# A decoder layer on one core: the layer norm's deviation and the rounding of tokens given to GpSimd

## The chip, the cores and the metric

The kernel runs on one core of one Trainium2 chip. The metric is the device time of one execution in microseconds: the median of three runs of the kernel before was 274.95 us (274.36 to 274.95).

## The reference

One post-norm decoder layer over 8 sequences of 128 tokens with 128 features, float32:

- `x = layernorm(x + self_attention(x))`, 16 heads of 8, with a learned relative position bias;
- `x = layernorm(x + cross_attention(x, ctx))`, 16 heads, causal mask;
- `x = layernorm(x + moe(x))`: a router gives 64 sigmoid scores to each token, adds a correction bias, keeps 4 of 8 groups of experts by the sum of each group's two best scores, takes the 8 best experts of those, and weighs their outputs by the normalised scores times 2.5. An expert is `square(relu(x @ up)) @ down` with 64 inner columns. A shared expert of 256 inner columns is added.

`layernorm(x)` is `(x - mean) / sqrt(var + 1e-5)`. The change touches how `1 / sqrt(var + 1e-5)` and one rounded copy of the tokens are made.

## The kernel before

**Tiling.** A unit is four heads of one sequence: a tile of 128 queries by 4 x 128 keys that fills one PSUM bank. Each attention has 8 sequences x 4 units = 32 units; the two attentions are the 64 steps `STAGES` of one software pipeline. B counts the sequences of both attentions: B = 0 to 7 is self attention, B = 8 to 15 cross attention, in which b = B - 8 is the sequence. Every engine goes through its own copy of the loop `for s in range(STEPS)`, and the order inside a step is written out by hand; nothing but semaphores holds one engine to another.

**One step.** TensorE makes the scores of unit s (`scores`), VectorE the negative maxima (`maxima`, L1309 or L1315; in the first half of the cross attention it subtracts them too for every other unit, L1311), ScalarE the exponentials (`exps`, L1066 or four instructions at L1071), TensorE transposes the probabilities two steps later (L843), VectorE or ScalarE copies them out of PSUM (L1322, L1080), and TensorE multiplies them with the values (L853).

**The end of a sequence.** Some steps after its last unit, a sequence passes a chain: ScalarE copies the head outputs out (step 4B + 6, L1086), TensorE turns them (L870), VectorE divides by the softmax's sum (L1330, L1331), TensorE turns and projects (L878, L883), VectorE adds the residual and makes mean and variance (`residual`, step 4B + 10, L1341 to L1343, counted by `mom_ready`), ScalarE makes the deviation (step 4B + 11) as `exp(-0.5 * ln(var + eps))` in two one-column instructions (`log_variance` L1098, `deviation` L1104, counted by `rstd_ready`), VectorE normalises (`layer_norm`, step 4B + 12, L1348), TensorE turns the tokens (L890) and ScalarE copies them out of PSUM (`tokens_out`, step 4B + 13). For the cross attention `tokens_out` copies twice: rounded to the matmul's type as `x2_hi` (L1115) and in full as `x2_t` (L1116), counted by `xt_out`. GpSimd subtracts the two to get `x2_lo` (`tokens_low`, L659). The experts' matmuls use both parts.

**The routing** is made for two sequences at a time, `BATCHES` q = 0 to 3. In q = 0 and q = 1, which run inside the cross attention (from steps 51 and 59), GpSimd and VectorE take turns: GpSimd `r_one` (L669), VectorE reciprocal (L1370), GpSimd `biased` (L671), VectorE the groups' best (L1383 to L1399), GpSimd `masked` (L676), VectorE the chosen experts (L1413 to L1420), GpSimd `weight` (L681), VectorE sum and reciprocal (L1431 to L1435), GpSimd `comb` (L685), ScalarE logarithm and two exponentials for a square root (`first_roots`, L1144 to L1147), GpSimd the root (L690 to L692). These are all of `route_share(q)` on GpSimd. Each hand-over is a wait: VectorE stands in its own order at L1370 until `r_one` is there, and at L1413 until `masked` is. GpSimd's order before is `tokens_low(0)`, `tokens_low(1)`, `route_share(0)`, `tokens_low(2)`, `tokens_low(3)`, `route_share(1)`.

**The experts.** From step 65 on, a unit k of the experts is an up projection, ReLU times root on VectorE (L1470), a square twice on ScalarE (L1162, L1163), their difference on GpSimd (L706) and the down projection; 68 units, the first 34 for sequences 0 to 3. TensorE may start them only after `turn_weights(0)` (L913), which waits for the roots of q = 0 and q = 1 (`root_made`). The routing of q = 2 and 3 runs on VectorE alone, between the experts' units. `tokens_low(4)` to `tokens_low(7)` stand on GpSimd before its unit k = 16.

Of the kernel before, what the change touches and what calls it, by code (L numbers as in the profile page):

```python
# [16 lines left out]
ALU = mybir.AluOpType  # L17
# [3 lines left out]
NB, L, D = 8, 128, 128  # L21
# [16 lines left out]
HB = 4  # L38
# [21 lines left out]
GATHERED, BACK, TURN, PROJ, LOG, NORM, TOKENS, USE = 6, 8, 9, 10, 11, 12, 13, 14  # L60
# [21 lines left out]
def at_step(s, offset):  # L82

    B, rest = divmod(s - offset, NG)
    return B if rest == 0 and 0 <= B < 2 * NB else None
# [70 lines left out]
    return U % 4 != 3 if U < NU else U % 4 == 0 and U < STAGES - 3 * NG  # L156


def shifted_by_vector(U):

    return NU <= U < NU + 4 * NG and U % 2 == 1
# [13 lines left out]
def decoder_layer(nc, x, ctx_in, qkv_w, qkv_b, proj_w, proj_b, rel_emb, wq, wk, wv, wo,  # L175
                  router_w, corr, up_w, down_w, sh_up, sh_down, out):
    with ExitStack() as ctx:
        def sb(name, shape, dt=F32):
            return ctx.enter_context(nc.sbuf_tensor(name, shape, dt))

        def sem(name):
            return ctx.enter_context(nc.semaphore(name))
# [19 lines left out]
        x2_hi = sb("x2_hi", [128, NB * L], F32R)  # L202
# [73 lines left out]
        ln_var = sb("ln_var", [128, 2, 1])  # L276
        rstd = sb("rstd", [128, 2, 1])
        eps_col = sb("eps_col", [128, 1])
        x1_tok = x2_tok = x_tok
        x2_t = x_t  # L280

# [120 lines left out]
        ot_out = sem("ot_out")  # L402
        ont_out = sem("ont_out")
        rstd_ready = sem("rstd_ready")
        xt_out = sem("xt_out")
        qc_out = sem("qc_out")
        logit_exp = sem("logit_exp")
# [15 lines left out]
        def first_root_tiles(q):  # L423

            seqs = BATCHES[q][0]
            if q < 2:
                at = slice(seqs[0] % HB, seqs[0] % HB + len(seqs))
                return root0[:, at, :], root_inv[:, at, :]
            at = 2 * len(seqs) * E * (q - 2)
            return tuple(ps[BX][:, at + n * len(seqs) * E:at + (n + 1) * len(seqs) * E]  # L430
                         .rearrange("p (n e) -> p n e", e=E) for n in range(2))
# [142 lines left out]
        def _(pool):  # L574
            chain = [0]

            def link(ins):
# [21 lines left out]
            link(nc.gpsimd.memset(causal[:, :], 0.0))  # L599
            nc.gpsimd.affine_select(out=causal[:, :], in_=causal[:, :], compare_op=ALU.is_ge, fill=CAUSAL,  # L600
                                    base=0, pattern=[[-1, L]], channel_multiplier=1).then_inc(consts_made, 1)
            nc.gpsimd.memset(eps_col[:, :], EPS).then_inc(consts_made, 1)

            nc.gpsimd.memset(gscore[:, :, 8:16], -3.0e38).then_inc(consts_made, 1)
            nc.gpsimd.memset(glist[:, :, TOPG:8], -3.0e38).then_inc(consts_made, 1)
# [24 lines left out]
            for B in range(2 * NB):  # L630
                if 0 <= B - 3 < NB:
                    b = B - 3
# [23 lines left out]
            def tokens_low(b):  # L656
                cols = slice(b * L, (b + 1) * L)
                pool.wait_ge(xt_out, NB + b + 1)
                nc.gpsimd.tensor_tensor(x2_lo[:, cols], x2_t[:, cols], x2_hi[:, cols],  # L659
                                        ALU.subtract).then_inc(x2_split, 1)  # L660

            def route_share(q):

                seqs = BATCHES[q][0]
                size = len(seqs)
                at = slice(seqs[0], seqs[0] + size)
                pool.wait_ge(logit_exp, seqs[-1] + 1)
                pool.wait_ge(ld["corr"], 16)
                nc.gpsimd.tensor_scalar(r_one[:, at, :], r_exp[:, at, :], 1.0, None, ALU.add).then_inc(one_made, 1)  # L669
                pool.wait_ge(sig_made, q + 1)  # L670
                nc.gpsimd.tensor_tensor(biased[:, at, :], score[:, at, :],  # L671
                                        corr_row[:, :].unsqueeze(1).broadcast_to([128, size, E]), ALU.add)\
                    .then_inc(biased_made, 1)
                pool.wait_ge(keep_made, q + 1)
                pool.wait_ge(biased_made, q + 1)
                nc.gpsimd.tensor_tensor(masked[:, at, :].rearrange("p n (g e) -> p (n g) e", g=EG),  # L676
                                        biased[:, at, :].rearrange("p n (g e) -> p (n g) e", g=EG),
                                        gkeep[:, at, :].rearrange("p n g -> p (n g)").unsqueeze(2)
                                        .broadcast_to([128, size * EG, ES]), ALU.mult).then_inc(masked_made, 1)
                pool.wait_ge(chosen_made, q + 1)  # L680
                nc.gpsimd.tensor_tensor(weight[:, at, :], score[:, at, :], chosen[:, at, :], ALU.mult)\  # L681
                    .then_inc(weight_made, 1)
                pool.wait_ge(wrec_made, q + 1)
                pool.wait_ge(weight_made, q + 1)
                nc.gpsimd.tensor_tensor(comb[:, at, :], weight[:, at, :],  # L685
                                        wrec[:, at].unsqueeze(2).broadcast_to([128, size, E]), ALU.mult)\
                    .then_inc(comb_made, 1)
                base, inverse = first_root_tiles(q)
                pool.wait_ge(root_newton, q + 1)
                link(nc.gpsimd.tensor_tensor(root_sum[:, at, :], comb[:, at, :], inverse, ALU.mult))  # L690
                link(nc.gpsimd.tensor_tensor(inverse, root_sum[:, at, :], base, ALU.add))
                nc.gpsimd.tensor_tensor(root[:, at, :], inverse, chosen[:, at, :], ALU.mult).then_inc(root_made, 1)  # L692

            for q in range(2):
                for b in BATCHES[q][0]:
                    tokens_low(b)
                route_share(q)

            for k in range(2 * CH):
                if k == REST2:  # L700
                    for b in range(HB, NB):
                        tokens_low(b)
                pool.wait_ge(hi_ready, k + 1)
                if k >= R:
                    pool.wait_ge(down_done, k - R + 1)
                nc.gpsimd.tensor_tensor(unit_lo[:, k % R], unit[:, k % 3], unit_hi[:, k % R],  # L706
                                        ALU.subtract).then_inc(lo_ready, 1)
# [302 lines left out]
        def _(act):  # L1010
# [95 lines left out]
            def tokens_out(B):  # L1106
                act.wait_ge(xt_ready, B + 1)
                b = B % NB
                if 2 <= B < NB:
                    act.wait_ge(q_ready, B - 1)  # L1110
                if B == NB:
                    act.wait_ge(task_done, len(TASKS))
                dst = x1_t[:, b % 2, :] if B < NB else x2_t[:, b * L:(b + 1) * L]
                if B >= NB:
                    nc.scalar.copy(x2_hi[:, b * L:(b + 1) * L], ps[BM][:, 0:D])  # L1115
                nc.scalar.copy(dst, ps[BM][:, 0:D]).then_inc(xt_out, 1)  # L1116

# [56 lines left out]
            for s in range(STEPS):  # L1174
                k = s - MOE0
                if at_step(s, TURN) is not None:
                    turned_out(at_step(s, TURN))
                if at_step(s, TOKENS) is not None:
                    tokens_out(at_step(s, TOKENS))
                if s - 1 in CT:  # L1180
                    weights_out(CT.index(s - 1))
                if at_step(s, USE) is not None:
                    queries_out(at_step(s, USE))
                if s in ROOTS_AT:
                    first_roots(ROOTS_AT.index(s))
                if at_step(s, GATHERED) is not None:
                    outputs_out(at_step(s, GATHERED))
                if at_step(s, LOG) is not None:
                    log_variance(at_step(s, LOG))
                if 0 <= s - LT < STAGES and not probs_by_vector(s - LT):  # L1190
                    probs_out(s - LT)
                if at_step(s, LOG) is not None:
                    deviation(at_step(s, LOG))
                if s < STAGES:
                    exps(s)
                if 0 <= k < 2 * CH:
                    squares(k)
                if 0 <= k + 1 - NSH < EARLY:
                    root_out(k + 1 - NSH)
                if k == CH + LD:  # L1200
                    y_copy(0)
                if k == CH + LD + 5:
                    y_deviation(0)
# [15 lines left out]
        def _(dve):  # L1219
            chain = [0]  # L1220

            def link(ins):
                chain[0] += 1
                ins.then_inc(v_chain, 1)
                dve.wait_ge(v_chain, chain[0])
# [117 lines left out]
                nc.vector.bn_aggr(moments[:, B % 2, :], stats[:, B % 2, :]).then_inc(mom_ready, 1)  # L1343

            def layer_norm(B):
                dve.wait_ge(rstd_ready, B + 1)
                dst = (x1_tok if B < NB else x2_tok)[:, B % NB, :]
                nc.vector.scalar_tensor_tensor(dst, res[:, B % 2, :], moments[:, B % 2, 0:1],  # L1348
                                               rstd[:, B % 2, :].broadcast_to([128, D]),
                                               ALU.subtract, ALU.mult).then_inc(x_norm, 1)  # L1350
# [213 lines left out]
```

## Time and profile before

| what | value |
| --- | --- |
| median of three runs | 274.95 us |
| the profiled execution, its own time | 276.57 us |
| its span | 274.8 us |
| granted clock of TensorE, mean | 0.996 |
| TensorE busy | 255.9 us (93%) |
| VectorE busy | 197.8 us (72%) |
| ScalarE busy | 215.6 us (78%) |
| GpSimd busy | 149.3 us (54%) |

The span is the part of the execution in which instructions run; 1.8 us of the profiled execution's own time lie around it. Busy shares are means over stages that have different limits, so the stretches of the cross attention (about 108 to 164 us) and the experts (from about 164 us) have to be read apart. Records of VectorE and ScalarE overlap their successor's, because an instruction starts while the one before is still writing: the distance from start to start is what an instruction occupies, the length is its latency.

### The profile page before, as it was taken

To read this page: it belongs to the slowest core of one execution; us is meant where nothing else is said; L and a number is where in the kernel's file an instruction comes from. 1 tells how busy PE (TensorE), PEld (TensorE's weight loads), DVE (VectorE), ACT (ScalarE), POOL (GpSimd) and SP (SyncE) were. 2 spreads that over 40 slices of the span, in tenths; PEclk is the share of its full clock that TensorE was granted. 3 is DMA by queue.
4 is the path that set the end of the run, shared out by engine and by line. 5 is a ranking of instruction groups with operands and counts; after the bars stand their busy time and mean duration, and the time that the engine had idled before them with its cause. 6 is when DMAs were issued, how large, how long until landed. Compare 5 with 4: busy or idle time off the path is not lost.

```text
span 274.8 us, 6025 instructions
## 1 busy us (share of the span) xinstructions
PE 255.9 (93%) x1929; PEld 203.7 (74%) x1929; DVE 197.8 (72%) x542; ACT 215.6 (78%) x573; POOL 149.3 (54%) x153
## 2 busy tenths in 40 slices
PE   6989999999997999999988989899998999999991
PEld 5579999688886876777665655678886888788860
DVE  2598746678888889999886953788994556855524
ACT  7562660798986988999999997688897887698861
POOL 4009000854529575110205034588998998699982
PEclk9999999999999999999999999999999999999998
DMA  5719430297976656333310003998590997498201
GB/s 126 163 29 375 150 90 0 84 215 239 298 156 183 189 173 182 96 99 105 99 47 4 1 2 92 242 239 213 170 212 23 212 232 181 144 227 198 72 0 38
DMA packets 52547, 38.47 MB, mean 140 GB/s; under 512 B 15842, under 2 KB 43172, under 8 KB 52516
## 3 DMA queue, kind: packets, MB, share of 16 engines
q1 hardware_dynamic: 52516, 38.09, 52.7%
q8 instruction: 15, 0.25, 0.4%
q14 instruction: 16, 0.13, 0.2%
HBM read 31.00 MB, written 7.08 MB: 139 GB/s over the span
## 4 chain that ended last, share of the span: by engine, by line
PE 71%; DVE 11%; ACT 6%; issue 5%; POOL 4%; DMA 1%; SPq 0%; DVEq 0%; ACTq 0%; POOLq 0%
PE bank L806 27%; PE bank L788 10%; PE bank L843 8%; PE bank L853 5%; PE bank L823 4%; PE bank L831 4%; ACT probs L1071 4%; POOL unit_lo L706 3%; DVE neg_max L1315 2%; PE bank L734 2%; PE bank L828 2%; DVE x_tok L1348 2%; PE bank L870 1%; PE bank L741 1%; DMA x_tok<-in_x 1%
## 5 line engine op out<-in xcount | busy, mean ns | idle before, releaser
L706 POOL TENSOR_TENSOR unit_lo<-unit,unit_hi 128x512 fp32r<-128x512 f32 x68 | 86.6, 1295 | 14.4 <-ACT unit_hi L1163 13.5
L1071 ACT ACTIVATE probs<-bank,neg_max 128x128 f32<-128x128 f32 x224 | 66.0, 429 | 1.2 <-DVE neg_max L1315 1.0
L1470 DVE SCALAR_TENSOR_TENSOR scaled<-bank,roots 128x512 f32<-128x512 f32 x64 | 43.8, 686 | 25.6 <-PE bank L806 22.8
L1162 ACT ACTIVATE unit<-scaled 128x512 f32<-128x512 f32 x68 | 42.9, 631 | 16.7 <-DVE scaled L1470 15.2
L1315 DVE TENSOR_REDUCE neg_max<-bank 128x4 f32<-128x512 f32 x56 | 38.3, 684 | 11.7 <-PE bank L831 11.3
L843 PE MATMUL bank<-ident,probs 128*128 128x128 f32 x256 | 39.4, 276 | 2.9 <-ACT probs L1071 2.8
L1163 ACT ACTIVATE unit_hi<-scaled 128x512 fp32r<-128x512 f32 x68 | 42.1, 618 | 0.0
L806 PE MATMUL bank<-unit_hi,w_parts 128*128 128x512 f32 x128 | 39.8, 392 | 0.0
L806 PE MATMUL bank<-x_hi,w_parts 128*128 128x512 f32 x128 | 39.8, 392 | 0.0
L843 PEld LDWEIGHTS bank<-ident,probs 128*128 128x128 f32 x256 | 29.5, 140 | 9.8 <-ACT probs L1071 7.3
L831 PE MATMUL bank<-k_bd,q_stk 128*128 128x512 f32 x64 | 33.9, 530 | 0.0
L788 PE MATMUL bank<-spread,rel_t 128*128 128x128 f32 x256 | 28.9, 275 | 0.0
L788 PEld LDWEIGHTS bank<-spread,rel_t 128*128 128x128 f32 x256 | 28.7, 192 | 0.1
L806 PEld LDWEIGHTS bank<-x_hi,w_parts 128*128 128x128 f32 x128 | 23.8, 188 | 6.3 <-DVE scaled L1473 0.8
L806 PEld LDWEIGHTS bank<-unit_hi,w_parts 128*128 128x128 f32 x128 | 23.7, 188 | 4.7
L806 PE MATMUL bank<-unit_lo,w_parts 128*128 128x512 f32 x64 | 25.2, 393 | 0.3 <-POOL unit_lo L706 0.3
L1080 ACT COPY probs_t<-bank 128x512 f32<-128x512 f32 x35 | 24.1, 688 | 1.5 <-PE bank L843 1.5
L806 PE MATMUL bank<-x_lo,w_parts 128*128 128x512 f32 x64 | 25.0, 390 | 0.0
L1270 DVE TENSOR_SCALAR spread<-q_t,head_mask 128x256 f32<-128x256 f32 x64 | 18.2, 364 | 3.8 <-PE bank L788 2.0
L1322 DVE COPY probs_t<-bank 128x512 f32<-128x512 f32 x29 | 19.8, 682 | 0.6 <-PE bank L843 0.6
L853 PE MATMUL bank<-probs_t,v_aug 128*9 128x128 f32 x512 | 20.0, 274 | 0.0
L823 PE MATMUL bank<-ident,pos 128*128 128x128 f32 x128 | 20.0, 279 | 0.0
(213 smaller groups left out, 423.2 us busy)
## 6 DMA issues: line engine op xcount, KB each, us to landing
roots<-root_dram SPq DMA_DIRECT2D x62, 256.0 KB, 5.1
q_stk<-q_dram SPq DMA_DIRECT2D x16, 128.0 KB, 3.3
k_bd<-k_dram SPq DMA_DIRECT2D x32, 64.0 KB, 2.6
incoming<-in_L_ffn_up_w SPq DMA_DIRECT2D x4, 512.0 KB, 5.4
incoming<-in_L_ffn_down_w SPq DMA_DIRECT2D x4, 512.0 KB, 4.2
q_stk<-qc_dram SPq DMA_DIRECT2D x16, 128.0 KB, 2.8
k_bd<-kc_dram SPq DMA_DIRECT2D x32, 64.0 KB, 2.3
k_dram<-k_hi SPq DMA_DIRECT2D x2, 512.0 KB, 3.4
```

The costliest lines, as they stand in the source:

```text
L706: nc.gpsimd.tensor_tensor(unit_lo[:, k % R], unit[:, k % 3], unit_hi[:, k % R], ALU.subtract).then_inc(lo_ready, 1)
L788: last = nc.tensor.matmul(bank_of(f"bias{n}")[:, m * 128:(m + 1) * 128], rel_t[:, L - 1 - i:2 * L - 1 - i], q_spread[:, i // 32 % 2, i % 3 ...
L806: ins = nc.tensor.matmul(bank, w[a], act[b], start=(first and n == 0), stop=(last and n == 2), skip_group_check=True)
L823: nc.tensor.matmul(bank[:, h4 * L:(h4 + 1) * L], pos[:, row, :], ident[:, :], start=(h4 == 0), stop=False, is_transpose=True, skip_group_c ...
L831: nc.tensor.matmul(bank[:, :], q_stk[r][:, g, :], k_bd[r][:, g].rearrange("p h j -> p (h j)"), start=False, stop=True, skip_group_check=Tr ...
L843: last = nc.tensor.transpose(ps[BP[U % 2]][:, h4 * L:(h4 + 1) * L], probs[:, U % 3, h4 * L:(h4 + 1) * L], ident[:, :])
L853: last = nc.tensor.matmul(ps[BO][32 * h4:32 * h4 + NV, g * L:(g + 1) * L], v_aug[:, B // NB, B % NB, head_of(g, h4), :], probs_t[:, U % 3, ...
L1071: last = nc.scalar.activation(probs[:, U % 3, h4 * L:(h4 + 1) * L], ps[BS[U % 3]][:, h4 * L:(h4 + 1) * L], ACT.Exp, bias=neg_max[:, U % 4, ...
L1162: nc.scalar.activation(unit[:, k % 3], scaled[:, k % 3], ACT.Square)
L1163: nc.scalar.activation(unit_hi[:, k % R], scaled[:, k % 3], ACT.Square).then_inc(hi_ready, 1)
L1315: nc.vector.tensor_reduce(neg_max[:, U % 4, :], s4, AX.X, ALU.max, negate=True)\
L1470: ins = nc.vector.scalar_tensor_tensor(scaled[:, k % 3], h, 0.0, roots[:, n % ROOT_RING, c % ROOTS], ALU.max, ALU.mult)
```

## The change

For B = 8 to 13 (six sequences of the cross attention) ScalarE no longer makes the deviation. GpSimd makes it in two one-column instructions, an addition of eps and a power with exponent -0.5, with a semaphore wait between them, and VectorE's `layer_norm` waits for that. For b = 0 to 4 ScalarE no longer copies the tokens rounded; GpSimd rounds them from `x2_t` ahead of its subtraction, with a wait between. `route_share` is cut into four functions, and GpSimd's order is written out anew: the six deviations and `tokens_low(0)` to `tokens_low(4)` stand between the parts of the routing. `tokens_low(4)` moves from GpSimd's unit k = 16 to this place.

```diff
+def deviation_by_pool(B):
+    return NB <= B < 2 * NB - 2
+def tokens_by_pool(b):
+    return b <= HB
...
+            link(nc.gpsimd.memset(minus_half[:, :], -0.5))
             nc.gpsimd.memset(eps_col[:, :], EPS).then_inc(consts_made, 1)
+            pool.wait_ge(consts_made, 2)
...
             def tokens_low(b):
                 cols = slice(b * L, (b + 1) * L)
                 pool.wait_ge(xt_out, NB + b + 1)
+                if tokens_by_pool(b):
+                    link(nc.gpsimd.tensor_copy(x2_hi[:, cols], x2_t[:, cols]))
                 nc.gpsimd.tensor_tensor(x2_lo[:, cols], x2_t[:, cols], x2_hi[:, cols],
                                         ALU.subtract).then_inc(x2_split, 1)
+            def deviation(B):
+                pool.wait_ge(mom_ready, B + 1)
+                link(nc.gpsimd.tensor_tensor(ln_var[:, B % 2], moments[:, B % 2, 1:2], eps_col[:, :], ALU.add))
+                nc.gpsimd.tensor_tensor(rstd[:, B % 2], ln_var[:, B % 2], minus_half[:, :], ALU.pow)\
+                    .then_inc(rstd_pooled, 1)
...
-            for q in range(2):
-                for b in BATCHES[q][0]:
-                    tokens_low(b)
-                route_share(q)
+            deviation(NB)
+            tokens_low(0)
+            deviation(NB + 1)
+            tokens_low(1)
+            deviation(NB + 2)
+            route_biased(0)
+            tokens_low(2)
+            deviation(NB + 3)
+            route_masked(0)
+            route_weighted(0)
+            route_root(0)
+            tokens_low(3)
+            deviation(NB + 4)
+            route_biased(1)
+            tokens_low(4)
+            deviation(NB + 5)
+            route_masked(1)
+            route_weighted(1)
+            route_root(1)
             for k in range(2 * CH):
                 if k == REST2:
-                    for b in range(HB, NB):
+                    for b in range(HB + 1, NB):
                         tokens_low(b)
...
-                if B >= NB:
+                if B >= NB and not tokens_by_pool(b):
                     nc.scalar.copy(x2_hi[:, b * L:(b + 1) * L], ps[BM][:, 0:D])
...
-                if at_step(s, LOG) is not None:
+                if at_step(s, LOG) is not None and not deviation_by_pool(at_step(s, LOG)):
                     log_variance(at_step(s, LOG))
...
-                if at_step(s, LOG) is not None:
+                if at_step(s, LOG) is not None and not deviation_by_pool(at_step(s, LOG)):
                     deviation(at_step(s, LOG))
...
             def layer_norm(B):
-                dve.wait_ge(rstd_ready, B + 1)
+                if deviation_by_pool(B):
+                    dve.wait_ge(rstd_pooled, B - NB + 1)
+                else:
+                    dve.wait_ge(rstd_ready, B + 1 - sum(deviation_by_pool(n) for n in range(B)))
```

## Rows read from the trace of the kernel before

**Rows 1.** By stretch: length, busy us (count) of five engines, granted clock, DMA share, GB/s.

```profile
120.00:130.00 10.00, 10.00 (x105) 7.43 (x104) 9.51 (x22) 9.61 (x33) 1.21 (x3) 1.00 0.35 96
134.50:148.00 13.50, 11.88 (x111) 7.91 (x109) 11.67 (x54) 13.24 (x49) 3.21 (x8) 1.00 0.15 41
148.00:161.00 13.00, 11.67 (x126) 8.26 (x125) 10.62 (x50) 13.00 (x49) 3.15 (x7) 1.00 0.00 1
194.00:207.00 13.00, 12.40 (x55) 9.90 (x53) 11.84 (x53) 11.72 (x24) 13.00 (x14) 1.00 0.67 173
```

**Rows 2.** Chain that ended last, 134 to 160 us: start, length, what.

```profile
134.86 0.62 DVE neg_max L1315
...
142.32 0.42 POOL masked L676
...
145.44 0.41 POOL comb L685
...
158.20 0.42 POOL masked L676
```

**Rows 3.** Timeline of TensorE: start, length, operation, [idle before, releaser].

```profile
164.37 0.62 PE L913 MATMUL bank<-ident,root 128*64 128x128 f32 x4 [0.47 <-POOL root L692]
```

**Rows 4.** Timeline of ScalarE, same columns, 135 to 140 us.

```profile
135.97 0.49 ACT L1098 ACTIVATE ln_var<-moments,eps_col 128x1 f32<-128x1 f32 x1
136.16 0.78 ACT L1080 COPY probs_t<-bank 128x512 f32<-128x512 f32 x1
136.62 0.42 ACT L1104 ACTIVATE rstd<-ln_var 128x1 f32<-128x1 f32 x1
136.73 1.35 ACT L1071 ACTIVATE probs<-bank,neg_max 128x128 f32<-128x128 f32 x4
...
139.35 0.57 ACT L1115 CAST x_hi<-bank 128x128 fp32r<-128x128 f32 x1
139.51 0.58 ACT L1116 COPY x_t<-bank 128x128 f32<-128x128 f32 x1
```

**Rows 5.** Timeline of VectorE, 122 to 152 us.

```profile
122.49 0.18 DVE L1343 BATCH_NORM_AGGREGATE moments<-stats 128x2 f32<-128x6 f32 x1
...
124.99 0.34 DVE L1348 SCALAR_TENSOR_TENSOR x_tok<-res,moments,rstd 128x128 f32<-128x128 f32 x1
...
134.68 0.18 DVE L1343 BATCH_NORM_AGGREGATE moments<-stats 128x2 f32<-128x6 f32 x1
...
135.52 0.95 DVE L1370 RECIPROCAL score<-r_one 128x128 f32<-128x128 f32 x1
...
142.00 0.18 DVE L1343 BATCH_NORM_AGGREGATE moments<-stats 128x2 f32<-128x6 f32 x1
142.10 0.14 DVE L1399 TENSOR_TENSOR gkeep<-grep,gscore 128x16 f32<-128x16 f32 x1
142.83 0.35 DVE L1413 MAX8 etop<-masked 128x8 f32<-128x64 f32 x2 [0.59 <-POOL masked L676]
...
149.96 0.18 DVE L1343 BATCH_NORM_AGGREGATE moments<-stats 128x2 f32<-128x6 f32 x1
...
151.41 0.94 DVE L1370 RECIPROCAL score<-r_one 128x128 f32<-128x128 f32 x1
```

**Rows 6.** Timeline of GpSimd, 134 to 151 us.

```profile
134.85 0.54 POOL L669 TENSOR_SCALAR r_one<-r_exp 128x128 f32<-128x128 f32 x1 [1.20 <-ACT r_exp L1129]
...
150.56 0.53 POOL L669 TENSOR_SCALAR r_one<-r_exp 128x128 f32<-128x128 f32 x1 [1.21 <-ACT r_exp L1129]
```

**Rows 7.** GpSimd's instructions by line: shapes, count, busy us, mean ns, idle.

```profile
L602 POOL MEMSET eps_col<- 128x1 f32 x1 | 0.1, 99 | 0.0
...
L659 POOL TENSOR_TENSOR x_lo<-x_t,x_hi 128x128 fp32r<-128x128 f32 x8 | 3.5, 459 | 10.2 <-ACT x_t L1116 10.1
...
L706 POOL TENSOR_TENSOR unit_lo<-unit,unit_hi 128x512 fp32r<-128x512 f32 x68 | 86.6, 1295 | 14.4 <-ACT unit_hi L1163 13.5
```

**Rows 8.** Waits, 134 to 166 us: us in total, times, longest.

```profile
PEld bank L843 <- ACT probs L1071: 5.0, 9, 1.1
```

More of the change, by code:

```diff
@@ L278, in decoder_layer @@
         eps_col = sb("eps_col", [128, 1])
+        minus_half = sb("minus_half", [128, 1])
         x1_tok = x2_tok = x_tok
@@ L404, in decoder_layer @@
         rstd_ready = sem("rstd_ready")
+        rstd_pooled = sem("rstd_pooled")
         xt_out = sem("xt_out")
@@ L658, in tokens_low, with seqs_at, route_biased @@
                 pool.wait_ge(xt_out, NB + b + 1)
+                if tokens_by_pool(b):
+                    link(nc.gpsimd.tensor_copy(x2_hi[:, cols], x2_t[:, cols]))
                 nc.gpsimd.tensor_tensor(x2_lo[:, cols], x2_t[:, cols], x2_hi[:, cols],
                                         ALU.subtract).then_inc(x2_split, 1)
-            def route_share(q):
+            def deviation(B):
[3 more added lines that the diff above has]
+                    .then_inc(rstd_pooled, 1)
+            def seqs_at(q):
                 seqs = BATCHES[q][0]
-                size = len(seqs)
-                at = slice(seqs[0], seqs[0] + size)
+                return seqs, len(seqs), slice(seqs[0], seqs[0] + len(seqs))
+            def route_biased(q):
+                seqs, size, at = seqs_at(q)
                 pool.wait_ge(logit_exp, seqs[-1] + 1)
@@ L673, in route_share, with route_masked @@
                     .then_inc(biased_made, 1)
+            def route_masked(q):
+                seqs, size, at = seqs_at(q)
                 pool.wait_ge(keep_made, q + 1)
@@ L679, in route_share, with route_weighted @@
                                         .broadcast_to([128, size * EG, ES]), ALU.mult).then_inc(masked_made, 1)
+            def route_weighted(q):
+                seqs, size, at = seqs_at(q)
                 pool.wait_ge(chosen_made, q + 1)
@@ L687, in route_share, with route_root @@
                     .then_inc(comb_made, 1)
+            def route_root(q):
+                seqs, size, at = seqs_at(q)
                 base, inverse = first_root_tiles(q)
```

## The prediction

> **What bounds the kernel now.** I read the stretches first, then the chain of waits, then the timelines of the four engines, always in the stretch that the change touches: the cross attention, 108 to 164 us. Its first half is TensorE's: between 120 and 130 us it is busy for 10.00 us of 10.00 [rows 1]. From 134.5 to 161 us it no longer is (11.88 of 13.50 and 11.67 of 13.00 us), and ScalarE looks like the limit: 13.24 of 13.50 and 13.00 of 13.00 us [rows 1]. On that view alone, work taken from ScalarE is a gain. The chain says something else. From 134.86 us it goes through VectorE's maxima, GpSimd's `masked` at 142.32 and `comb` at 145.44 [rows 2], then through ScalarE's root and a short stretch of TensorE, and through VectorE and `masked` at 158.20 again for the second batch. It ends at 164.37 us: TensorE has stood idle for 0.47 us until GpSimd's `root`, and only then may the experts begin [rows 3]. So in these 30 us the path is the to and fro of VectorE and GpSimd over the routing; ScalarE is full beside it. VectorE's timeline confirms it: between 134.86 and 145.4 us its one idle stretch is 0.59 us, in front of L1413, and GpSimd's `masked` ends it [rows 5].
>
> What such a path charges for is latency on GpSimd between VectorE's instruction and VectorE's next one. The change puts six deviations on just this engine, four of them inside the routing.
>
> **What goes.** Six times two one-column instructions and five copies leave ScalarE. From start to start the logarithm occupies 136.16 - 135.97 = 0.19 us, the exponential 136.73 - 136.62 = 0.11 and the rounded copy 139.51 - 139.35 = 0.16 [rows 4]; altogether 6 x 0.30 + 5 x 0.16 = 2.6 us. Two pairs and two copies lie before 134.5 us, where TensorE is full, and give nothing there. Four pairs and three copies (4 x 0.30 + 3 x 0.16 = 1.7 us) lie where ScalarE is full but not on the chain. Worth 0 by the chain and 1.7 at most; I take 0, because VectorE's order from 134.86 to `comb` has no wait for ScalarE in it, and what follows `comb` waits for `comb`.
>
> **What comes: the prices.** No row shows a power, nor a GpSimd arithmetic instruction on one column. Two of one form give the fixed part: 128x512 takes 1.295 us, 128x128 takes 0.459 [rows 7], which is 0.836 / 384 = 2.18 ns a column, and 0.459 - 127 x 0.00218 = 0.18 us for one column (an estimate). I take 0.18 for the addition of eps. The power, P, has this as its likely floor; the hard floor is the one-column memset's 0.10 us, and as a ceiling I take a whole 128x512 subtraction, 1.30 us (all rows 7), as if the series behind a power were as long as 512 columns. I take P = 0.40, next to the 0.459 of a 128x128 subtraction: the fixed 0.18 and as much again and a bit for arithmetic. A hand-over costs about 0.08 us: `gkeep` ends at 142.10 + 0.14 = 142.24 [rows 5] and `masked` starts at 142.32 [rows 2].
>
> **What comes: the places.** Four times GpSimd now has a deviation in front of what VectorE waits for.
>
> 1. `deviation(10)` before `r_one` of batch 0. The moments are there at 134.68 + 0.18 = 134.86 [rows 5]. Addition 134.94 to 135.12, hand-over, power 135.20 to 135.20 + P, `r_one` right behind it with its 0.54 us: done at 135.74 + P, before at 134.85 + 0.54 = 135.39 [rows 6]. VectorE took it up at 135.52 [rows 5] after the maxima that left it free at about 135.46, so there is no slack: late by 0.35 + P = 0.75 us.
> 2. `deviation(11)` before `masked` of batch 0. `residual(11)` stands on VectorE just before `gkeep`; moments at 142.18, `gkeep` at 142.24 [rows 5]. GpSimd takes the deviation first: 142.26 to 142.44, 142.52 to 142.52 + P, `masked` at about 142.54 + P, where it was 142.32: late by 0.22 + P = 0.62 us. VectorE already stands idle there, so each nanosecond shows.
> 3. `deviation(12)` before `r_one` of batch 1. Moments at 150.14 [rows 5], power done at 150.48 + P; `r_one` was at 150.56 [rows 6] and is now done at about 151.04 + P, plus hand-over 151.12 + P. VectorE comes for it at 151.41 [rows 5]: late by P - 0.29 = 0.11 us.
> 4. `deviation(13)` before `masked` of batch 1: the pattern of 2 again (`masked` at 158.20 [rows 2]), 0.62 us.
>
> Sum: 0.75 + 0.62 + 0.11 + 0.62 = 2.1 us. As a formula: 0.79 + 3P + max(0, P - 0.29), which is 1.1 at P = 0.10 and 5.7 at P = 1.30.
>
> Nothing downstream takes this up: VectorE is back to back behind each of the four places, ScalarE's roots wait for `comb`, and TensorE waits for `root`. The experts then begin later by the sum and run as before.
>
> **What is covered.** `deviation(8)` and `deviation(9)` fall into TensorE's part. The first has from 122.49 + 0.18 = 122.67 to 124.99 us, when VectorE normalises [rows 5]: 2.3 us for an addition, a hand-over and P; without that cover it would cost what P has above 2.0. The other deviations are wanted as much later. GpSimd's copy and subtraction for `tokens_low(0)` to `tokens_low(4)` start when `xt_out` comes and are over before the next moments; about 0.9 us in gaps of 1.2 us and more ([rows 6] shows two of these gaps). At k = 16 GpSimd has one 0.46 us subtraction [rows 7] less. From 194 to 207 us it is busy for 13.00 of 13.00 us, but VectorE with its own routing is at 11.84 and TensorE at 12.40 [rows 1]: worth 0 to 0.46; I take 0, since the routing of VectorE paces this stretch. One more one-column memset and two waits at the start cost nothing, as GpSimd's next work there waits for VectorE.
>
> **A rule to weigh.** ScalarE is at 13.00 of 13.00 us in 148 to 161 us [rows 1]. The Trainium skill (Perfetto Trace Analysis, Identifying the Most-Contended Engine) wants the engine of highest occupancy relieved first, which in this stretch is what the change does. By that rule the sum would be the 1.7 us gained of the first rival; by the chain it is a loss.
>
> **Rivals.**
>
> - *ScalarE was the limit after all.* TensorE waits for ScalarE's probabilities 9 times and 5.0 us in all between 134 and 166 us [rows 8]. If these waits set the pace, and the lateness on VectorE is absorbed, the kernel gains the 1.7 us that leave ScalarE: 273.3 us. It decides if VectorE's lateness at 1 to 4 stays under what it can wait, that is if VectorE's maxima are not taken up at once by ScalarE. Against it: the chain, and VectorE without idle time. Chance 0.12.
> - *Both about cancel,* P near 0.10 and up to 0.46 us back from k = 16 and some from ScalarE: +0.3 us, 275.3. Chance 0.14.
> - *The power is long.* P from 0.8 to 1.3 us: 0.79 + 3 x 1.0 + 0.71 = 4.5 us at P = 1.0, 279.5 us. For it: it is a series and not one operation; against: one column only. Chance 0.15.
> - *The first power alone is long* (its code has to come first). It decides from its cover of 2.0 us on; at twice that, 4.0 us, VectorE is late by 2.0 us once at 124.99 and TensorE, which waits for the tokens soon after, stops: with the 2.1 us, 279.1 us. No row speaks for it. Chance 0.03. The Trainium skill (GPSIMD Engine Reference, Instruction dispatch) has about 6 us for the first call into a freshly loaded library; by that it would be some 281 us, and no row here shows such a call.
>
> **How the numbers follow.** The forecast, P between 0.1 and 0.8, holds 0.56. The sum is made against the profiled execution (276.57 us, span 274.8); the difference is set on the median of the runs, 274.95: 274.95 + 2.1 = 277.1 us. The forecast's own range is +1.1 to +3.7, 276.0 to 278.7. To hold 8 in 10 the range takes in the cancelling case and most of the long power: 274.6 to 280.0. A measurement of this kernel tells about 0.3% (0.8 us) from no change. Slower by more: the forecast but for a few hundredths, and both long-power cases, 0.73; within: 0.15; faster: 0.12.
>
> **What would show it.** In the profile after, `masked` at L676's place starts about 0.3 + P behind `gkeep`, twice, with VectorE idle before L1413 for about 1.2 us instead of 0.59; VectorE idle before the reciprocal of batch 0, hardly before that of batch 1; the power's length is the number to read first. TensorE's L913 starts about 2 us later than 164.37, and from there to the end all lengths are as before. ScalarE has idle time in 134 to 161 us that nobody uses. I am wrong if L913 starts at 164 or earlier, if the length from L913 to the end changes by over 0.4 us, or if VectorE's new waits don't appear.

## The result and the profile after

The changed kernel takes 280.37 us in the median of six runs (277.02 to 281.59), against 274.95 before. The chip gives some executions of both kernels a longer time; without these the ratio is 1.0131, 95% interval 1.0069 to 1.0193, which is 278.6 us: slower by 3.6 us (1.9 to 5.3 by the interval). The profiled execution took 281.18 us, its span is 279.4 us (274.8 before), TensorE's mean clock 0.989 (0.996 before).

GpSimd's two new instructions, by line (columns as in [rows 7]):

```profile
L682 POOL TENSOR_TENSOR rstd<-ln_var,minus_half 128x1 f32<-128x1 f32 x6 | 3.4, 561 | 0.5
...
L681 POOL TENSOR_TENSOR ln_var<-moments,eps_col 128x1 f32<-128x1 f32 x6 | 1.1, 191 | 9.1 <-DVE moments L1392 9.0
```

The power takes 0.561 us, the addition 0.191. GpSimd's timeline has them in front of `r_one` of batch 0, `masked` of batch 0 and `r_one` of batch 1:

```profile
135.79 0.19 POOL L681 TENSOR_TENSOR ln_var<-moments,eps_col 128x1 f32<-128x1 f32 x1 [1.37 <-DVE moments L1392]
136.06 0.55 POOL L682 TENSOR_TENSOR rstd<-ln_var,minus_half 128x1 f32<-128x1 f32 x1
136.59 0.55 POOL L694 TENSOR_SCALAR r_one<-r_exp 128x128 f32<-128x128 f32 x1
...
144.01 0.19 POOL L681 TENSOR_TENSOR ln_var<-moments,eps_col 128x1 f32<-128x1 f32 x1 [2.85 <-DVE moments L1392]
144.28 0.57 POOL L682 TENSOR_TENSOR rstd<-ln_var,minus_half 128x1 f32<-128x1 f32 x1
144.82 0.41 POOL L704 TENSOR_TENSOR masked<-biased,gkeep 128x128 f32<-128x128 f32 x1
...
153.38 0.19 POOL L681 TENSOR_TENSOR ln_var<-moments,eps_col 128x1 f32<-128x1 f32 x1 [1.34 <-DVE moments L1392]
153.65 0.55 POOL L682 TENSOR_TENSOR rstd<-ln_var,minus_half 128x1 f32<-128x1 f32 x1
154.18 0.54 POOL L694 TENSOR_SCALAR r_one<-r_exp 128x128 f32<-128x128 f32 x1
```

VectorE's timeline answers to [rows 5]:

```profile
137.27 0.95 DVE L1422 RECIPROCAL score<-r_one 128x128 f32<-128x128 f32 x1 [0.95 <-POOL r_one L694]
...
143.75 0.18 DVE L1392 BATCH_NORM_AGGREGATE moments<-stats 128x2 f32<-128x6 f32 x1
143.85 0.14 DVE L1451 TENSOR_TENSOR gkeep<-grep,gscore 128x16 f32<-128x16 f32 x1
145.33 0.35 DVE L1465 MAX8 etop<-masked 128x8 f32<-128x64 f32 x2 [1.33 <-POOL masked L704]
...
155.29 0.94 DVE L1422 RECIPROCAL score<-r_one 128x128 f32<-128x128 f32 x1
...
163.35 0.35 DVE L1465 MAX8 etop<-masked 128x8 f32<-128x64 f32 x2 [1.33 <-POOL masked L704]
```

Two figures in brackets are new. In front of the reciprocal VectorE now stands idle for 0.95 us until `r_one` (none before), and in front of the best-eight for 1.33 us until `masked` (0.59 before), in both batches. `gkeep` ends at 143.99 us, but `masked` starts at 144.82, because the addition and the power go first.

The stretches of the two profiles, each from the start of one instruction to the start of another; B names the sequence whose moments (L1343 before, L1392 after) are meant. TensorE's turn of the roots (L913 before, L962 after) is the transposition behind which the experts begin:

```profile
168.99 0.63 PE L962 MATMUL bank<-ident,root 128*64 128x128 f32 x4 [0.45 <-POOL root L726]
```

| stretch | before, us | after, us | difference |
| --- | --- | --- | --- |
| start to moments of B = 7 | 116.27 | 117.11 | 0.84 |
| to moments of B = 10 | 18.41 | 18.42 | 0.01 |
| to reciprocal, batch 0 (place 1) | 0.84 | 1.74 | 0.90 |
| to best eight, batch 0 (place 2) | 7.31 | 8.06 | 0.75 |
| to moments of B = 12 | 7.13 | 7.79 | 0.66 |
| to reciprocal, batch 1 (place 3) | 1.45 | 2.17 | 0.72 |
| to best eight, batch 1 (place 4) | 7.30 | 8.06 | 0.76 |
| to TensorE's turn of the roots | 5.66 | 5.64 | -0.02 |
| to the end | 110.43 | 110.41 | -0.02 |

The part after the turn of the roots is the same to 0.02 us, so nothing was given back or lost in the experts. The four places are there. Three lines are not of the prediction's kind: 0.84 us before B = 7, where both kernels have the same work; 0.66 us in a stretch where nothing of the change stands in VectorE's way; and place 3, whose 0.72 us are 0.43 more than the 0.29 that it costs in an experiment below in which the clock holds. TensorE's own windows explain the last two (length, busy us, granted clock, DMA share, GB/s):

```profile
146.00:148.00 2.00, 0.95 (x11) 1.00 0.03 8
148.00:150.00 2.00, 0.99 (x7) 1.00 0.00 0
150.00:151.00 1.00, 0.81 (x5) 0.79 0.02 8
151.00:152.00 1.00, 1.00 (x5) 0.50 0.00 0
152.00:153.00 1.00, 1.00 (x12) 0.50 0.00 0
153.00:154.00 1.00, 1.00 (x17) 0.51 0.00 0
154.00:155.00 1.00, 1.00 (x8) 1.00 0.00 0
```

From about 150.6 to 154.0 us TensorE runs at half clock, 1.2 instead of 2.4 GHz. Its timeline shows what it did before that, and the same two instructions in the kernel before follow:

```profile
149.01 0.33 PE L927 MATMUL bank<-ident,o_norm 128*128 128x128 f32 x1 [2.06 <-DVE o_norm L1380]
...
150.88 1.12 PE L892 MATMUL bank<-ident,probs 128*128 128x128 f32 x4 [0.19 <-ACT probs L1120]
```

```profile
146.51 0.33 PE L878 MATMUL bank<-ident,o_norm 128*128 128x128 f32 x1 [0.73 <-DVE o_norm L1331]
...
148.39 0.66 PE L843 MATMUL bank<-ident,probs 128*128 128x128 f32 x4 [0.19 <-ACT probs L1071]
```

It stood idle for 2.06 us, since the division of the head outputs (L1380) is queued on VectorE behind the delayed routing; in the kernel before the same idle stretch was 0.73 us. The clock falls about 1.6 us after TensorE has begun again at 149.01, and the four transposes of L892 take 1.12 us instead of 0.66.

ScalarE did get its free time: 10.87 of 13.50 us busy where it had 13.24, and 12.02 of 13.00 where it had 13.00 [rows 1].

```profile
134.50:148.00 13.50, 11.20 (x118) 7.46 (x116) 10.65 (x52) 10.87 (x38) 4.13 (x11) 1.00 0.15 41
148.00:161.00 13.00, 11.80 (x106) 8.54 (x106) 9.32 (x41) 12.02 (x43) 4.92 (x12) 0.87 0.00 1
```

And it spends it in waiting for VectorE (waits, 134 to 172 us, after and then before; columns as in [rows 8]):

```profile
ACT probs L1120 <- DVE neg_max L1364: 4.2, 3, 1.8
```

```profile
ACT probs L1071 <- DVE neg_max L1315: 0.2, 1, 0.2
```

### The profile page after: what moved, and what is told of

Same layout as the page of the kernel before. It is cut to its first block, busy times and chain, and to the rows that moved or that the text cites. A ratio compares the mean times of both kernels' runs of the same rounds, so it can differ in the third digit from the quotient of the medians.

```text
span 279.4 us, 6026 instructions
## 1 busy us (share of the span) xinstructions
PE 256.1 (92%) x1929; PEld 204.7 (73%) x1929; DVE 198.4 (71%) x542; ACT 213.7 (76%) x556; POOL 155.5 (56%) x171
## 4 chain that ended last, share of the span: by engine, by line
PE 64%; DVE 12%; issue 7%; ACT 7%; POOL 6%; DMA 2%; SPq 1%; DVEq 0%; POOLq 0%; ACTq 0%
PE bank L855 24%; PE bank L837 10%; PE bank L892 7%; PE bank L902 4%; POOL unit_lo L755 4%; ACT probs L1120 4%; PE bank L872 4%; PE bank L880 3%; DMA rel_raw<-in_L_attn_rel_emb 2%; DVE x_tok L1400 2%; DVE neg_max L1364 2%; PE bank L877 2%; PE bank L790 1%; PE bank L919 1%; PE bank L783 1%
## 5 line engine op out<-in xcount | busy, mean ns | idle before, releaser
L1120 ACT ACTIVATE probs<-bank,neg_max 128x128 f32<-128x128 f32 x224 | 63.8, 389 | 5.3 <-DVE neg_max L1364 5.1
L892 PE MATMUL bank<-ident,probs 128*128 128x128 f32 x256 | 39.5, 277 | 2.0 <-ACT probs L1120 1.9
L892 PEld LDWEIGHTS bank<-ident,probs 128*128 128x128 f32 x256 | 30.3, 142 | 7.7 <-ACT probs L1120 4.5
L1129 ACT COPY probs_t<-bank 128x512 f32<-128x512 f32 x35 | 21.8, 622 | 1.6 <-PE bank L892 1.5
```

Source lines behind the costliest of these rows:

```text
L892: last = nc.tensor.transpose(ps[BP[U % 2]][:, h4 * L:(h4 + 1) * L], probs[:, U % 3, h4 * L:(h4 + 1) * L], ident[:, :])
L1120: last = nc.scalar.activation(probs[:, U % 3, h4 * L:(h4 + 1) * L], ps[BS[U % 3]][:, h4 * L:(h4 + 1) * L], ACT.Exp, bias=neg_max[:, U % 4, ...
```

## The experiments

Theory A: the loss is the latency of addition, hand-over and power in front of what VectorE waits for, and a fall of TensorE's clock behind the longer idle stretch. The rivals were the load on GpSimd or the shared port (B), ScalarE's relief being worth something (C), clock falls by chance (D) and, for the filling work, its own cost (E). The stretch from the moments of B = 7 to the turn of the roots ("the stretch" below) is 48.10 us before and 51.88 after.

**Another order on GpSimd.** The same instructions, with `r_one` cut off from `route_biased`:

```diff
+            route_one(0)
             deviation(NB + 2)
             route_biased(0)
             tokens_low(2)
-            deviation(NB + 3)
             route_masked(0)
+            deviation(NB + 3)
             route_weighted(0)
...
+            route_one(1)
             deviation(NB + 4)
             route_biased(1)
             tokens_low(4)
-            deviation(NB + 5)
             route_masked(1)
+            deviation(NB + 5)
```

> The changed kernel with the same instructions in another order on GpSimd: deviation(10) and (12) stand behind r_one and before biased, deviation(11) and (13) behind masked and before weight. Theory A (the loss is the deviation's 0.19 + 0.08 + 0.56 us in front of what VectorE waits for, and a granted clock that falls behind the long idle stretch that this leaves on TensorE): the four places cost nothing, VectorE's idle time before L1465's max is 0.6 us as in the kernel before, the clock stays at 0.996, the time is that of the kernel before within 0.5 us (274.5 to 275.5). Rival B (it is GpSimd's load itself, copies and powers wherever they stand, by the shared port or by fewer free moments): still slower than before by over 1.5 us. Rival C (ScalarE's relief is worth something once the waits are gone): faster than before by up to 1.7 us.

Measured: 275.75 us, ratio to the kernel before 0.9973 (0.9928 to 1.0019); the stretch is 48.23 us. GpSimd and then VectorE in its second batch:

```profile
159.06 0.46 POOL L675 TENSOR_TENSOR x_lo<-x_t,x_hi 128x128 fp32r<-128x128 f32 x1
161.43 0.41 POOL L707 TENSOR_TENSOR masked<-biased,gkeep 128x128 f32<-128x128 f32 x1 [1.92 <-DVE gkeep L1456]
161.80 0.19 POOL L681 TENSOR_TENSOR ln_var<-moments,eps_col 128x1 f32<-128x1 f32 x1
162.07 0.55 POOL L682 TENSOR_TENSOR rstd<-ln_var,minus_half 128x1 f32<-128x1 f32 x1
```

```profile
159.07 0.47 DVE L1448 COPY glist<-gtop 128x8 f32<-128x8 f32 x1
...
161.94 0.35 DVE L1470 MAX8 etop<-masked 128x8 f32<-128x64 f32 x2 [0.59 <-POOL masked L707]
```

The wait is 0.59 us again, `masked` comes first, and the addition and the power lie behind it in GpSimd's free time. All of the loss is gone with the same instructions on the same engines: B falls. C finds no support: the stretch is no shorter than before, though the interval of the times alone would still allow a gain of 0.7%. The clock is 1.00 from 120 us on; the profile's mean is 0.985 and not the 0.996 expected, because the clock fell in the self attention, before the stretch. What is left of 0.13 us is place 1 0.14 us shorter than before and place 4 0.30 longer: the copy into `glist` at 159.07 takes 0.47 us, where it takes 0.17 elsewhere, and beside it runs GpSimd's 128x128 subtraction of 159.06.

**Filling work on TensorE.**

```diff
-                    for n in range(2 if U >= STAGES - 2 * NG else 1):
+                    for n in range(10 if U == 57 else 2 if U >= STAGES - 2 * NG else 1):
```

> The changed kernel with the mask's matmul repeated 10 times instead of twice in the scores of step 57, which fills about 1.7 of the 2.65 us in which TensorE stands idle before it falls to half clock (the result is the same, each repeat writes the same values). Theory A: the clock stays at 1.00 in 148 to 161 us, the 1.4 us that the fall cost are gone, and what is left over the kernel before is the sum of the four places, 2.1 to 2.7 us (277.0 to 277.7). Rival D (the low clock is chance of the execution and not the idle stretch's doing): as often at low clock as the changed kernel, median 280. Rival E (filling work delays TensorE's own): slower than the changed kernel at full clock, over 278.

Measured: 279.96 us, ratio 1.0134 (1.0085 to 1.0183). In its profile the clock holds and the stretch is 50.78 us: 2.68 more than before, in the places 0.90, 0.75, 0.29 and 0.75. (The expectation's idle stretch of 2.65 us is counted from the start of the last matmul; TensorE is idle for 2.06 of it.) The median did not drop to A's 277.0 to 277.7: the kernel before had 276.89 on this chip, and the self attention's scatter, which the last experiments take away, is larger than the 1.1 us looked for. So this run decides the price of the places and not the clock. Of E nothing shows in the stretch, as the next kernel, without the filling work, has the same 50.78 us. But outside the span the filled kernel's twelve executions have 2.3 us in the mean, and the next kernel's 1.8; these 0.5 us are a cost of the filled kernel whose cause stays open.

**Each half of the change alone.** First the deviations without the copies (`tokens_low(4)` goes back to GpSimd's unit k = 16), then the copies without the deviations:

```diff
 def tokens_by_pool(b):
-    return b <= HB
+    return False
...
-            tokens_low(4)
...
-                    for b in range(HB + 1, NB):
+                    for b in range(HB, NB):
```

> Only the deviations are on GpSimd; ScalarE makes x2_hi for all eight sequences as before. Theory A: all of the loss is the deviations', so the same as the changed kernel: 277 where the clock holds, 280 where it falls. Rival B: the five copies have a share of it, and this is nearer to the kernel before by over 0.5 us.

```diff
 def deviation_by_pool(B):
-    return NB <= B < 2 * NB - 2
+    return False
...
-            deviation(NB)
...
-            deviation(NB + 5)
```

> Only the rounding of five sequences' tokens is on GpSimd; ScalarE makes all deviations. Theory A: these copies lie in gaps of GpSimd and cost nothing, ScalarE's 0.16 us each give nothing: 275.0 within 0.5 us, clock 0.996. Rival B: slower by over 0.5 us. Rival C: faster by up to 0.8 us.

Deviations alone: 279.12 us, ratio 1.0074 (1.0031 to 1.0117), stretch 50.78 us with the clock held, so the whole 2.68 us. Copies alone: 277.79 us, ratio 1.0035 (0.9984 to 1.0086), stretch 48.22. A's 275.0 within 0.5 us was missed by the median, but the kernel before had 276.89 on this chip and hour, and the stretch is longer by 0.12 us only. In the profile the excess lies in the self attention, which has nothing of the change (the moments of B = 7 come at 120.60 us, against 116.27); of the other executions this is not shown. In the stretch place 2 is 0.29 us longer, which is the `glist` copy again, and two other parts are 0.19 us shorter. VectorE's timeline and then GpSimd's:

```profile
144.38 0.48 DVE L1437 COPY glist<-gtop 128x8 f32<-128x8 f32 x1
```

```profile
144.37 0.46 POOL L675 TENSOR_TENSOR x_lo<-x_t,x_hi 128x128 fp32r<-128x128 f32 x1
```

The subtraction starts later than before, behind its new copy of 0.29 us, and so falls beside this copy of VectorE.

**The power made twice,** the second behind the first, without and with the filling work:

```diff
+                link(nc.gpsimd.tensor_tensor(rstd[:, B % 2], ln_var[:, B % 2], minus_half[:, :], ALU.pow))
                 nc.gpsimd.tensor_tensor(rstd[:, B % 2], ln_var[:, B % 2], minus_half[:, :], ALU.pow)\
```

> The changed kernel with each power made twice, one behind the other with a wait between: every deviation takes GpSimd 0.56 + 0.08 = 0.64 us longer. Theory A (latency at four places): from the moments of B = 10 to TensorE's turn of the roots each place is late by 0.64 us more than in the changed kernel at full clock, 4 x 0.64 = 2.6 us on top of 2.7; the two deviations at B = 8 and 9 stay covered (1.5 us of 2.3), so the stretch from the moments of B = 7 to those of B = 10 stays at 18.4 us. TensorE's idle stretch before batch 0's turn grows by 0.6 us, and a fall of its clock behind it is likelier than in the changed kernel. Rival B (the port, not the latency): less than 1 us more.

> The same with the mask's matmul repeated 10 times in step 57, so that TensorE has 1.7 us of filling work in the idle stretch. Theory A: the clock stays at 1.00 between 140 and 165 us and the stretch from the moments of B = 7 to the turn of the roots is 48.10 + 2.7 + 2.6 = 53.4 us. Rival D: the clock falls here as often as in power_twice.

Measured: 284.11 us (four runs, ratio 1.0298, 1.0068 to 1.0528) and 281.41 us (ratio 1.0200, 0.9972 to 1.0427). The stretches are 53.22 and 53.27 us, with 53.4 expected: the places cost 1.52, 1.37, 0.91 and 1.37 us, each 0.62 us more than with one power, and the stretch from B = 7 to B = 10 stays at 18.40, so the first two deviations are covered even at twice the length. Without filling, TensorE's idle stretch grew to 2.69 us:

```profile
147.91 0.33 PE L928 MATMUL bank<-ident,o_norm 128*128 128x128 f32 x1 [2.69 <-DVE o_norm L1381]
```

The expectation had a fall of the clock likelier behind it. None came there: the clock fell only from about 167 us on, behind the idle stretch of 1.96 us that the second batch leaves, and the part after the turn grew to 111.49 us by it. In the profile with filling it did not fall, though the second batch's idle stretch is 1.96 us there too. The intervals of the times are wide, so the dose is read from the stretches and not from the medians.

**The changed kernel once more,** unchanged.

> The changed kernel once more, unchanged, on the chip and in the hour of these. Theory A: from the moments of B = 7 to the turn of the roots 50.8 us where TensorE keeps its clock and 51.9 where it falls behind the idle stretch as in the first profile; everything after the turn 110.4 us. Time over the kernel before 2.7 us, or 3.8 with the fall. Differences beyond that lie before the moments of B = 7, in the self attention, where both kernels are the same.

Measured: 281.14 us, ratio 1.0147 (0.9888 to 1.0405). The interval is too wide to decide anything by the time. The stretch is 51.84 us; the clock is 0.71 between 150 and 155 us, again behind an idle stretch of 2.07 us. The part after the turn is 110.42.

**Collisions in the self attention.** In the nine profiles so far the moments of B = 7 come between 114.63 and 120.60 us. In this part VectorE's `layer_norm` is 0.34 us long in some sequences and up to 2.4 in others. Between the first two profiles it accounts for the difference: from the moments of B = 0 to those of B = 7 they take 50.53 and 51.52 us, 0.99 more, and the layer norms between are 0.98 us longer in sum. In the changed kernel's first profile, VectorE and then GpSimd:

```profile
105.57 2.10 DVE L1400 SCALAR_TENSOR_TENSOR x_tok<-res,moments,rstd 128x128 f32<-128x128 f32 x1
```

```profile
105.18 2.34 POOL L667 TENSOR_TENSOR w_parts<-incoming,w_parts 128x1024 fp32r<-128x1024 f32 x1
```

GpSimd's subtraction of an expert weights' piece ends at 107.52; the `layer_norm` that began beside it ends at 107.67. I cut that subtraction in the kernel before:

```diff
-                    nc.gpsimd.tensor_tensor(w_parts[:, B, 1], incoming[:, B % 2], w_parts[:, B, 0],
-                                            ALU.subtract).then_inc(w_split, 1)
+                    for part in range(4):
+                        at = slice(part * 256, (part + 1) * 256)
+                        ins = nc.gpsimd.tensor_tensor(w_parts[:, B, 1, at], incoming[:, B % 2, at],
+                                                      w_parts[:, B, 0, at], ALU.subtract)
+                    ins.then_inc(w_split, 1)
```

> The kernel before with GpSimd's subtraction of 128x1024 expert weights (eight of them, 2.37 us each, in the self attention) cut into four of 128x256, about 0.72 us each. Theory F (VectorE's layer norm at L1348, 0.34 us where alone and up to 2.4 where it falls on such a subtraction, waits until that instruction is done, and these collisions are the scatter between executions): no L1348 longer than 0.34 + 0.75 us, the stretch from the moments of B = 0 to those of B = 7 shorter than the 50.5 us of the kernel before by 1 to 3 us, less scatter, and the time 1 to 3 us below the kernel before. Rival G (the port is shared element by element, or the wait is for something else): L1348 as long as before, and the time longer by up to 3 us, since GpSimd pays 3 x 0.18 us more for each of eight.

Measured: 274.00 us (272.38 to 275.55), against 277.85 for the kernel before on the same chip in the same hour; ratio 0.9968 (0.9852 to 1.0083), an interval that holds no change as well as a gain. The longest `layer_norm` of the self attention is 0.75 us, beside four subtractions of 0.7 us each instead of one of 2.4. VectorE, then GpSimd:

```profile
81.18 0.75 DVE L1351 SCALAR_TENSOR_TENSOR x_tok<-res,moments,rstd 128x128 f32<-128x128 f32 x1
```

```profile
79.68 2.84 POOL L655 TENSOR_TENSOR w_parts<-incoming,w_parts 128x256 fp32r<-128x256 f32 x4
```

The stretch from the moments of B = 0 to B = 7 is 48.74 us (50.53 before). F holds: VectorE waits for the end of GpSimd's instruction, and a shorter one is a shorter wait. G would have left the `layer_norm` as long as it was. In all five profiles with the cut subtraction, this one and those of the next four kernels, VectorE has the moments of B = 7 between 112.79 and 114.28 us. The longest `layer_norm` of their self attention is 0.86 us beside such a piece, and 0.94 beside GpSimd's uncut copy of 128x1024 (1.04 us).

**On that quieter ground, four kernels on one chip:** the cut kernel before, and the changed kernel, the changed kernel with filling and the reordered kernel, each with the same cut.

> The kernel before with the cut subtraction once more, as the base for the next three on one chip. By theory F 274 us within 1 us, scatter about half of the kernel before's.

> The changed kernel with the same cut subtraction in the self attention, so that the scatter before the change's stretch is small. Theory A: slower than the cut kernel before by 2.7 us where the clock holds and 3.8 where it falls behind TensorE's 2.07 us idle stretch: 276.7 to 278. If the loss in the first comparisons was partly the self attention's scatter, the difference is nearer to 2.7.

> The same with filling matmuls in step 57 (10 repeats of the mask's matmul). Theory A with the idle stretch as the cause of the falls: mean clock higher than changed_split's and 0.5 to 1.1 us faster than it. Rival D (falls are chance): the same time and the same clocks as changed_split.

> The reordered kernel with the cut subtraction: the deviations on GpSimd, none in front of what VectorE waits for. From the profiles of the single parts (48.23 us in the stretch against 48.10) it should be level with the cut kernel before within 0.5 us; if ScalarE's relief is worth anything, up to 1 us faster.

| with the cut subtraction | median, us | ratio to the uncut kernel before (95%) | the stretch, us | executions with mean clock below 0.990 |
| --- | --- | --- | --- | --- |
| before | 273.79 | 0.9949 (0.9918 to 0.9980) | 48.08 | 0 of 12 |
| changed | 278.35 | 1.0107 (1.0057 to 1.0158) | 51.78 | 5 of 6 |
| changed, filled | 277.41 | 1.0086 (1.0060 to 1.0113) | 50.79 | 0 of 12 |
| reordered | 274.52 | 0.9961 (0.9925 to 0.9998) | 48.25 | 0 of 12 |

TensorE's windows in the changed kernel with the cut, and then in the filled one:

```profile
144.00:146.00 2.00, 0.15 (x1) 0.91 0.00 0
146.00:148.00 2.00, 2.00 (x9) 0.50 0.01 4
148.00:150.00 2.00, 2.00 (x22) 0.74 0.00 0
```

```profile
144.00:146.00 2.00, 1.83 (x9) 1.00 0.00 0
146.00:148.00 2.00, 1.68 (x9) 1.00 0.01 4
148.00:150.00 2.00, 1.95 (x27) 1.00 0.00 0
```

Busy for 0.15 of 2.00 us, TensorE comes back at half clock; busy for 1.83 of 2.00 us with the same waits on VectorE, it keeps it. With 5 of 6 executions against 0 of 12, D falls: the falls come with the idle stretch, and go with it. Whether one comes in a given execution still varies: in the profile of the deviations alone the clock held behind 2.07 us, and with two powers behind 2.69. The filling work is worth 278.35 - 277.41 = 0.94 us, which A's 0.5 to 1.1 had, and the profiles' stretches say the same (0.99). The changed kernel costs 4.6 us here, which is above A's 2.7 to 3.8; the filled one costs 3.6 with 2.7 in the stretch. About 0.2 us of the rest is time outside the span (1.8 us in the other kernels' executions, 2.0 in the mean and up to 2.3 in the filled one's); the other 0.7 lies before B = 7 or in executions that have no profile, and stays open. The reordered kernel is 0.7 us slower than the cut kernel before, a little more than the 0.5 allowed for; 0.17 of it are in the stretch. So ScalarE's relief gave nothing here either, and C falls.

The fastest kernel found is the kernel before with the cut subtraction: it beats the kernel before by 0.5% (ratio 0.9949, 0.9918 to 0.9980) and the changed one by more.

## Why the prediction was right or wrong, point by point

- **What bounds: held.** The path was the to and fro of VectorE and GpSimd, and ScalarE, the fullest engine at 13.00 of 13.00 us, was beside it. Freed time there was spent in waiting (4.2 us in three waits for the maxima, where it was 0.2), and the reordered kernel gains nothing by it. The Trainium skill's advice (Perfetto Trace Analysis, Identifying the Most-Contended Engine) to relieve the engine of highest occupancy first did not bear out here: chain and VectorE's idle time decided.
- **The price of the power: mis-sized.** 0.40 us was taken, 0.56 it was; 0.18 for the addition was 0.19. Within the bounds of 0.10 to 1.30, and above the row that it was taken from (0.459 for 128x128 columns).
- **The four places: held, with the right P.** The formula 0.79 + 3P + max(0, P - 0.29) gives 2.74 us at P = 0.56. Measured where the clock holds: 0.90 + 0.75 + 0.29 + 0.75 = 2.69 us (2.68 over the whole stretch). Place by place the formula has 0.91, 0.78, 0.27 and 0.78. Of the 2.1 us forecast for the places, the term at fault is P.
- **What is covered: held.** B = 7 to B = 10 takes 18.41 and 18.42 us, and 18.40 with two powers. GpSimd's smaller load at k = 16 was worth nothing: the part after the turn of the roots is 110.4 us in every profile but one.
- **The price of TensorE's wait: missed.** The sum has TensorE wait and the rest run as before. The idle stretch that VectorE's lateness leaves on TensorE, 2.06 us, also costs its clock: 1.10 us more in the first profile (the stretch's 3.78 less the 2.68 of the places), 0.66 in the stretch to the moments of B = 12 and 0.43 at place 3. The prediction read TensorE's busy share, 11.88 of 13.50 us, as a sign that it was not the limit, and put what becomes of its clock when it is left idle at nothing, without a reason.
- **The copies at `tokens_low`: covered, with one exception.** They cost nothing in GpSimd's own order. But where a subtraction comes beside VectorE's `glist` copy, as in the reordered kernel and in that of the copies alone, that copy takes 0.30 us longer. The prediction did not look for what GpSimd's instructions do to VectorE's beside them.
- **The time: the forecast of 277.1 us is short by 1.5** against the 278.6 us of the ratio, inside its interval of 1.9 to 5.3 us, and the six runs' own median, 280.37, lies past the range's end of 280.0. Of the span's 4.6 us in the profile, 2.68 are the places, 1.10 the clock, and 0.84 lie before B = 7, where a `layer_norm` fell on GpSimd's subtraction for 2.10 us. So L913's place (L962) starts 4.6 us later in the profile and not the 2 us forecast. From there to the end the lengths are as before, and VectorE's new waits appear where they were forecast.
- **The rivals.** ScalarE as the limit is refuted by the reordered kernel, in which its relief is worth nothing, and with it the cancelling of both, which also wanted P near 0.10. The long power (0.8 us and more) and the slow first power did not come: the six powers take 0.550 to 0.572 us, the first at 123.86 us 0.57.

## What to carry to other kernels

A full engine is worth relieving only where somebody waits for it; read the chain and the idle time of the engine that would receive the work's result, then ask what stands in the receiving engine's queue in front of it. Work moved to an engine that takes turns with another belongs behind the instruction the other waits for, not in front: the same twelve instructions cost 2.7 us or 0.1 by their order alone. And a wait that leaves TensorE idle for 2 us, as here, is to be priced twice, once for the wait and once for the clock that may fall after it.

## What the runs showed of the hardware

- GpSimd's power of one column by 128 partitions takes 0.56 us, three times the addition of the same shape (0.19), and more than a subtraction over 128 columns (0.46).
- Behind an idle stretch of 2.06 or 2.07 us TensorE's clock fell from 2.4 to 1.2 GHz in three of four profiles, each time for about 3.4 us (an estimate from the windows' mean clocks): about 1.6 us after it had begun again in the first profile, and at about its return in the changed kernel with the cut subtraction. It kept its clock through such an idle stretch in the profile of the deviations alone, and through 2.69 us with two powers, so the outcome is not certain in each execution.
- VectorE's `layer_norm`, which reads two operands in SBUF, waits for the end of a GpSimd subtraction that runs at its start: 2.10 us instead of 0.34. A VectorE copy of 128x8 from SBUF to SBUF beside a GpSimd instruction takes 0.47 instead of 0.17. The Trainium skill (GPSIMD Engine Reference, Specifications) says that GpSimd's access to SBUF is shared with VectorE and that VectorE instructions with two SBUF inputs or in a two-port mode contend for it; the traces agree, and show that the wait lasts as long as the other's instruction: in the self attention the `layer_norm` takes at most 0.86 us beside the 0.7 us pieces of the cut subtraction. Clock can go with it: in the profiles of the reordered kernel and of the copies alone, a `layer_norm` of 2.35 and of 2.22 us is followed by a mean clock of 0.86 and 0.83 between 110 and 120 us. In the profile of the deviations alone, with 2.36 us, the clock held.
